# A patch embedding in chunks of 128 features, with four pixel buffers, in front of an attention and mixture-of-experts kernel

**Profile.** The page is one execution under the profiler, slowest core; times in us unless marked ns, Lnnn a source line. Parts: engine busy times, 40 slices in busy tenths (PEclk is TensorE's granted clock), DMA queues, the critical chain, the costliest instruction groups (busy, mean ns, idle before and its releaser), DMA issues.

```text
span 1153.5 us, 31509 instructions
## 1 busy us (share of the span) xinstructions
PE 914.3 (79%) x10696; PEld 790.4 (69%) x10697; DVE 726.1 (63%) x2400; ACT 471.1 (41%) x932; POOL 490.0 (42%) x832
## 2 busy tenths in 40 slices
PE   0688497877889985788898888898629998899985
PEld 0687386766778884677787777787527776777764
DVE  5457566676676674577877888787744444444442
ACT  0113243443443332455555545555414444344442
POOL 4933334334334436335565646565622333322322
PEclk9888555555555565565555565555558999899998
DMA  8645202112100000000000000010032222222221
GB/s 193 164 132 144 73 2 78 46 41 82 45 0 0 0 1 1 2 2 12 28 13 9 30 9 13 9 30 10 24 97 30 30 36 34 34 31 34 34 34 22
DMA packets 30955, 46.41 MB, mean 40 GB/s; under 512 B 5688, under 2 KB 24027, under 8 KB 30883
## 3 DMA queue, kind: packets, MB, share of 16 engines
q1 hardware_dynamic: 19096, 33.16, 10.4%
q0 software_dynamic: 9984, 8.76, 5.2%
q10 hardware_dynamic: 1834, 3.95, 1.3%
HBM read 32.92 MB, written 11.72 MB: 39 GB/s over the span
## 4 chain that ended last, share of the span: by engine, by line
PE 35%; issue 24%; POOL 18%; DVE 13%; DMA 6%; ACT 2%; SPq 1%; POOLq 1%; DVEq 0%; ACTq 0%
PE ps_s L1398 13%; POOL p_lo L582 9%; PE ps_q L1283 6%; PE ps_q L1212 4%; DMA pixT<-in_pixT 3%; POOL routed L641 2%; DVE mpad L1051 2%; PE ps_o L1291 2%; PE ps_q L1411 2%; PE ps_v L1298 2%; DVE x L1161 2%; DVE xs L1170 1%; POOL rstd_s L616 1%; PE ps_a L1327 1%; POOL stream L625 1%
## 5 line engine op out<-in xcount | busy, mean ns | idle before, releaser
L582 POOL TENSOR_TENSOR p_lo<-probs,p_hi 81x243 f16<-81x243 f32 x256 | 164.7, 674 | 184.6 <-ACT probs L741 183.5
L1283 PE MATMUL ps_q<-aT,w_qk 96*128 96x81 f16 x2304 | 169.4, 271 | 41.1 <-DVE aT L994 26.4
L1283 PEld LDWEIGHTS ps_q<-aT,w_qk 96*128 96x128 f16 x2304 | 158.2, 145 | 53.8 <-DVE aT L994 30.3
L1398 PE MATMUL ps_s<-xs,w 97*128 97x128 f16 (+1 forms) x1728 | 160.2, 237 | 28.8 <-issue 17.9
L1398 PEld LDWEIGHTS ps_s<-xs,w 97*128 (+1 forms) x1728 | 127.9, 103 | 62.6 <-issue 39.1
L1174 DVE TENSOR_TENSOR hs<-h,hs 128x384 f16<-128x384 f32 x96 | 53.0, 553 | 126.6 <-ACT hs L802 126.6
L1342 PE MATMUL ps_q<-values,p_hi 81*81 81x33 f16 x768 | 106.8, 220 | 9.4 <-DVE k_low L1037 5.2
L1342 PEld LDWEIGHTS ps_q<-values,p_hi 81*81 81x81 f16 x768 | 101.9, 168 | 14.2 <-issue 6.9
L1344 PE MATMUL ps_q<-values,p_lo 81*81 81x17 f16 x768 | 104.8, 209 | 0.0
L1344 PEld LDWEIGHTS ps_q<-values,p_lo 81*81 81x81 f16 x768 | 99.5, 170 | 0.0
L654 POOL TENSOR_TENSOR tick<-minus_one,eps 1x1 f32<-1x1 f32 x48 | 8.6, 180 | 203.2 <-ACT ys L810 174.9
(11 more groups left out here) (223 smaller groups left out, 2016.6 us busy)
## 6 DMA issues: line engine op xcount, KB each, us to landing
w_whole<-in_e SPq DMA_DIRECT2D x16, 576.0 KB
pix<-in_pix SPq DMA_DIRECT2D x16, 367.5 KB
pixT<-in_pixT SPq DMA_DIRECT2D x16, 367.5 KB, 4.7
picked<-routed SPq DMA_DIRECT2D x48, 97.0 KB, 1.9
w_center<-in_w_center SPq DMA_DIRECT2D x5, 576.0 KB, 11.5
out<-stream SPq DMA_DIRECT2D x4, 486.0 KB
w_qk<-in_qk ACTq DMA_DIRECT2D x2, 576.0 KB
routed<-rows,slot POOLq DMA_INDIRECT x64, 2.6
```

The lines of the kernel that those rows point to most:

```text
L582: last = tt(p_lo[:, p, r], probs[:, r], p_hi[:, p, r], ALU.subtract)
L1283: last = pe.matmul(ps_q[:, (a * GROUPS + g) * SEQ:(a * GROUPS + g + 1) * SEQ], w_qk16[:, block, w, c, a, g, :], aT[:, p, x, c, :], start=( ...
L1398: last = pe.matmul(ps_s[:, 2 * p + half, m * TILE:(m + 1) * TILE], w1[0:k, bass.ds(first + at, 128)], xs[0:k, p, x, c, :], start=(i == 0), ...
```

**Old kernel.**

- time, median of 3 runs: 1153.44 us (1153.13 to 1155.74)
- the profiled execution: 1155.36 us, its span 1153.5 us
- busy TensorE / its weight loads: 914.3 us (79%) / 790.4 us (69%)
- busy VectorE, ScalarE, GpSimd: 726.1 us (63%), 471.1 us (41%), 490.0 us (42%)
- the 16 DMA engines: 46.41 MB, mean 40 GB/s
- DMA in the first five of 40 slices (28.8 us each): 193, 164, 132, 144 and 73 GB/s

**Computes.**

```python
x5 = jnp.concatenate([x] + _shifts(x), axis=-1)          # right, left, down, up
tokens = _patchify(x5, 16)                               # (32, 49, 3840)
mu = jnp.mean(tokens, axis=-1, keepdims=True)
var = jnp.mean(jnp.square(tokens - mu), axis=-1, keepdims=True)
ln = (tokens - mu) * jax.lax.rsqrt(var + 1e-3) * gamma + beta
h = jnp.einsum('bnf,fd->bnd', ln, W) + b                 # (32, 49, 192)
h = jnp.concatenate([h, txt], axis=1)                    # (32, 81, 192)
h = h + attention(layernorm(h))                          # 12 heads
h = h + block(layernorm(h))                              # attention, then top 2 of 8 experts
```

**Modification.** The features go in chunks of 128, six of the patch and two of its surroundings (192, padded with zeros to 256), so that a step has eight matmuls in place of ten. Pixels have four buffers, and products four banks of PSUM. The attention weights are loaded by SyncE behind step 4, the text behind step 7, and small tables behind step 9; before, the text came first, the tables ahead of the pixels and the attention weights after the fold. The fold is done chunk by chunk on ScalarE, GpSimd and VectorE. The beta row is summed by 33 matmuls on TensorE as the weights arrive, and colsum by eight behind step 0, in place of the work on GpSimd. The factors are made in three batches, of 8, 6 and 2 steps, and the results move to the stream in four transfers for each of two queues. Loops of the stage are unrolled, and the intermediate copy of the statistics (mv_k) is gone.

```diff
-CENTER_CHUNKS = CENTER // KC
-FEATURE_CHUNKS = FEATURES // KC
+KE = 128
+CENTER_CHUNKS = CENTER // KE
+HALO_CHUNKS = -(-HALO // KE)
+FEATURE_CHUNKS = CENTER_CHUNKS + HALO_CHUNKS
+DEEP = 4
...
-BEHIND = PAIRS - 3 * BLOCKS
-MOVE_BEHIND = BEHIND + 2
+BATCHES = ((0, 8), (8, 14), (14, 16))
+MOVES = ((0, 6), (6, 10), (10, 14))
+LATE = (14, 16)
...
-            w_center = tmp("w_center", [KC, SHIFTS, CENTER_CHUNKS, DIM])
-            w_halo = tmp("w_halo", [KC, FEATURE_CHUNKS - CENTER_CHUNKS, DIM])
...
-
             w_qk = tmp("w_qk", [KC, BLOCKS, CHUNKS, 2, GROUPS, 128])
             w_v = tmp("w_v", [KC, BLOCKS, CHUNKS, DIM])
             w_p = tmp("w_p", [KC + 1, BLOCKS, CHUNKS, DIM])
+            raw = tmp("raw", [PAIR, PAIRS, DIM])
+            pix = tmp("pix", [PAIR, DEEP, FEATURES])
+            pixT = tmp("pixT", [KE, DEEP, FEATURE_CHUNKS, PAIR])
+            w_fold = tmp("w_fold", [KE, FEATURE_CHUNKS, DIM])
+            w_halo = tmp("w_halo", [KE, HALO_CHUNKS, DIM])
+            w_center = tmp("w_center", [KE, SHIFTS, CENTER_CHUNKS, DIM])
+            w_scaled = tmp("w_scaled", [KE, 2, CENTER_CHUNKS, DIM])
...
-            def load(k, p, known):
-                if known is None or known >= 2:
-
-                    sp.wait_ge(pix_used, k - 1)
-                    sp.wait_ge(emb_ps, k - 1)
-                sp.dma_start(pix[:, p, :], t["pix"][k]).then_inc(pix_in[p], 16)
+            for k in range(PAIRS):
+                p = k % DEEP
+                if k >= DEEP:
+                    sp.wait_ge(emb_ps, k - DEEP + 1)
                 sp.dma_start(pixT[:, p, :, :], t["pixT"][k]).then_inc(pixT_in[p], 16)
-
-            for name, tile in (("affine", affine), ("gate", w_gate), ("before", before), ("iota", iota),
...
-                move(sp, pair * 2, 0, moved_late[0], 2)
+                if k >= DEEP:
+                    sp.wait_ge(pix_used, k - DEEP + 1)
+                sp.dma_start(pix[0:KC, p, :], t["pix"][k, 0:KC]).then_inc(pix_in[p], 16)
+                sp.dma_start(pix[KC:PAIR, p, :], t["pix"][k, KC:PAIR]).then_inc(pix_in[p], 16)
+                if k == 4:
+                    for b in range(BLOCKS):
+                        sp.dma_start(w_qk[:, b], t["qk"][b]).then_inc(attn_in, 16)
+                        sp.dma_start(w_v[:, b], t["v"][b]).then_inc(attn_in, 16)
+                        sp.dma_start(w_p[0:KC, b], t["p"][b, 0:KC]).then_inc(attn_in, 16)
+                        sp.dma_start(w_p[KC:KC + 1, b], t["p"][b, KC:KC + 1]).then_inc(attn_in, 16)
+                if k == 7:
+                    sp.dma_start(stream[PATCHES:SEQ, :, :], t["txt"]).then_inc(text_in, 16)
+                if k == 9:
+                    for name, tile in (("affine", affine), ("gate", w_gate), ("before", before), ("iota", iota),
+                                       ("region", region), ("dest", dest), ("padding", padding), ("jota", jota)):
+                        sp.dma_start(tile[:], t[name]).then_inc(route_in, 16)
+            for first, last in MOVES:
+                move(sp, first, last, 0, emb_moved[0])
+            move(sp, *LATE, 0, moved_late[0])
...
-            for s in (3, 4):
-                pool.wait_ge(shift_in[s], 16)
...
-
+            pool.wait_ge(shift_in[3], 16)
+            nc.gpsimd.tensor_tensor(w_scaled[:, 1], w_center[:, 3],
+                                    gain[:, shift_chunk(3, 0):shift_chunk(4, 0)].unsqueeze(2)
+                                    .to_broadcast([KE, CENTER_CHUNKS, DIM]), ALU.mult).then_inc(scaled_pool, 1)
             pool.wait_ge(halo_in, 16)
             n = SHIFTS * CENTER_CHUNKS
             nc.gpsimd.tensor_tensor(w_fold[:, CENTER_CHUNKS:, :], w_halo[:, :, :],
-                                    gain[:, n:n + 2].unsqueeze(2).to_broadcast([KC, 2, DIM]), ALU.mult)\
-                .then_inc(scaled_pool, 1)
...
-                nc.gpsimd.tensor_tensor(total[:, 0:n], total_of, total_by, ALU.add).then_inc(offset_step, 1)
+                                    gain[:, n:n + HALO_CHUNKS].unsqueeze(2).to_broadcast([KE, HALO_CHUNKS, DIM]),
+                                    ALU.mult).then_inc(scaled_pool, 1)
 
...
-            act.wait_ge(folded, 1)
-            for b in range(BLOCKS):
-                act.dma_start(w_qk[:, b], t["qk"][b]).then_inc(attn_in, 16)
-                act.dma_start(w_v[:, b], t["v"][b]).then_inc(attn_in, 16)
-                act.dma_start(w_p[:, b], t["p"][b]).then_inc(attn_in, 16)
-
-            def stage(k, p):
+            act.wait_ge(small_in, 48)
+            act.wait_ge(shift_in[0], 16)
+            for c in range(CENTER_CHUNKS):
+                at = shift_chunk(0, c)
+                nc.scalar.activation(w_scaled[:, 0, c], w_center[:, 0, c], ACT.Copy, scale=gain[:, at:at + 1])\
+                    .then_inc(scaled_act, 1)
+
+            def stage(k):
 
                 act.wait_ge(emb_ps, k + 1)
-                nc.scalar.copy(raw[:, k, :], (ps_q, ps_a)[p][0:PAIR, 0:DIM]).then_inc(emb_raw, 1)
-
-            with act.Fori(0, BEHIND // 2) as pair:
-                stage(pair * 2, 0)
-                stage(pair * 2 + 1, 1)
+                nc.scalar.copy(raw[:, k, :], embedded(k)).then_inc(emb_raw, 1)
+
+            for k in range(3):
+                stage(k)
             act.wait_ge(sums_ps, 1)
             nc.scalar.copy(colsum[:, :], ps_v[0:PAIR, 0:DIM]).then_inc(sums_out, 1)
             nc.scalar.copy(bias_all[:, :], ps_v[0:PAIR, DIM:2 * DIM]).then_inc(sums_out, 1)
-
+            for k in range(3, 9):
+                stage(k)
             act.wait_ge(attn_in, ATTN_LOADS)
             weights = [(b, whole, parts) for b in range(BLOCKS)
                        for whole, parts in ((w_qk, w_qk16), (w_v, w_v16), (w_p, w_p16))]
             for i, (b, whole, parts) in enumerate(weights):
-                stage(BEHIND + i, i % 2)
                 nc.scalar.activation(whole[:, b], whole[:, b], ACT.Copy, scale=A_SCALE).then_inc(whole_scaled, 1)
                 act.wait_ge(whole_scaled, i + 1)
                 nc.scalar.copy(parts[:, b, 0], whole[:, b]).then_inc(w_hi_ready, 1)
-                if BEHIND + i >= MOVE_BEHIND:
-                    move(act, BEHIND + i - MOVE_BEHIND, 1, emb_moved[1])
-            with act.Fori((PAIRS - MOVE_BEHIND) // 2, PAIRS // 2) as pair:
-                move(act, pair * 2, 1, moved_late[1], 2)
+                stage(9 + i)
+            stage(15)
+            for first, last in MOVES:
+                move(act, first, last, 1, emb_moved[1])
+            move(act, *LATE, 1, moved_late[1])
 
...
-            dve.wait_ge(shift_in[0], 16)
-            then(nc.vector.tensor_tensor(w_scaled[:, 0], w_center[:, 0], gain[:, 0:CENTER_CHUNKS].unsqueeze(2)
-                                         .to_broadcast([KC, CENTER_CHUNKS, DIM]), ALU.mult))
-            for s in (1, 2):
+            stt = nc.vector.scalar_tensor_tensor
+
+            def add_shift(s, to, of, done):
                 dve.wait_ge(shift_in[s], 16)
                 for c in range(CENTER_CHUNKS):
-                    at = s * CENTER_CHUNKS + c
-                    last = nc.vector.scalar_tensor_tensor(out=w_scaled[:, 0, c], in0=w_center[:, s, c],
...
-                tile = pix[:, p, :]
+                    at = shift_chunk(s, c)
+                    if s == 1:
+                        dve.wait_ge(scaled_act, c + 1)
+                    stt(out=to[:, c], in0=w_center[:, s, c], scalar=gain[:, at:at + 1], in1=of[:, c],
+                        op0=ALU.mult, op1=ALU.add).then_inc(done, 1)
+
+            add_shift(1, w_scaled[:, 0], w_scaled[:, 0], summed)
+            dve.wait_ge(scaled_pool, 1)
+            add_shift(4, w_scaled[:, 1], w_scaled[:, 1], summed)
+            dve.wait_ge(summed, 2 * CENTER_CHUNKS)
+            nc.vector.tensor_tensor(w_scaled[:, 0], w_scaled[:, 0], w_scaled[:, 1], ALU.add).then_inc(summed, 1)
+            dve.wait_ge(summed, 2 * CENTER_CHUNKS + 1)
+            add_shift(2, w_fold, w_scaled[:, 0], folded)
+
+            def statistics(k):
+
+                p = k % 2
+                dve.wait_ge(pix_in[k % DEEP], 32 * (k // DEEP + 1))
+                tile = pix[:, k % DEEP, :]
...
+                dve.wait_ge(dve_step, base + 2)
+                nc.vector.bn_aggr(mv[:, k, 0], bn_c[:, p, :]).then_inc(dve_step, 1)
+                dve.wait_ge(dve_step, base + 3)
+                nc.vector.bn_aggr(mv[:, k, 1], bn_h[:, p, :]).then_inc(dve_step, 1)
                 dve.wait_ge(dve_step, base + 4)
                 dve.wait_ge(pix_used, k + 1)
-                if known is None or known >= 1:
-                    nc.vector.tensor_copy(mv[:, k - 1], mv_k[:, 1 - p]).then_inc(dve_step, 1)
-                nc.vector.bn_aggr(mv_k[:, p, 0], bn_c[:, p, :]).then_inc(dve_step, 1)
-                nc.vector.bn_aggr(mv_k[:, p, 1], bn_h[:, p, :]).then_inc(dve_step, 1)
-                nc.vector.bn_aggr(mv_k[:, p, 2], bn_e[:, p, :]).then_inc(dve_step, 1)
+                nc.vector.bn_aggr(mv[:, k, 2], bn_e[:, p, :]).then_inc(dve_step, 1)
```

(222 more changed lines are left out.)

1 line of the change is left out of this document (removed).

**Predicted.** DMA or VectorE should set the pace before attention: last pixels at 80 to 90 us plus a tail of about 16 start attention near 105 in place of 129.55, so 1153.4 - 24 = 1129 us, between 1119 and 1140.

**Outcome.** Change in run time: -2.4%.

The changed kernel takes 1126.88 us (median of 4 runs, 1125.58 to 1128.01) against 1153.85 us before: a ratio of 0.9763 with a 95% interval of 0.9746 to 0.9781, 27 us or 2.4% faster. The profiled execution took 1127.65 us, its span is 1125.8 us.

The account below looks back on a forecast made before the run.

Parts of the forecast that it names:

- The main cause: Pixel loading: two buffers make a load wait for the matmul that frees them; four remove that wait.
- The last pixels: End of pixel loading: about 18.3 MB at 213 to 237 GB/s takes 77 to 86 us, landing at 80 to 90.
- The start of attention: First large matmuls of attention: at about 105 us in place of 129.55.
- The rate of the weights: Loads before the last pixels: 3.1 MB of embedding weights counted within 18.3 MB, all at 213 to 237 GB/s.
- VectorE was forecast to end: Before attention: fold ending near 25 us, 16 x 2.7, two batches of factors and some finishing end at 83 to 90.
- A product: Matmul step of eight chunks: 2.8 us by the fast row (3.50 x 0.8), below the DMA and VectorE pace.
- The 41 extra matmuls: Sums on TensorE: the matmuls lie mostly under the arrival of weights.
- The tail: Last pixels to attention: about 16 us for statistics, factors, finishing, the move and first norm; 14 before from last product.
- All behind: Everything after attention starts: shifts unchanged, so 1153.4 - 24 = 1129 us.
- The rival: TensorE at low clock: steps of 5.3 us, sums and steps end near 121, time about 1159; chance of slower 0.03.

**Why the predicted time held while steps of it missed.**

The time was forecast at 1129 us and came out at 1126.88. The main cause is the one that was forecast: before, a load of pixels waited until the product of two steps earlier had freed its buffer, so that loads and products took turns and DMA stood idle almost half of the time. With loads that run ahead, DMA is busy 93% at 214 GB/s from 20 to 80 us, where it was 55% at 153 GB/s from 29 to 108 us. A step takes 3.9 us in place of 5.4, and the last product ends at 82.1 us in place of 115.3. The buffers are the largest part of it. Put alone into the kernel before, they brought it to 1134.9 us, 19 us less (ratio 0.9833). In the changed kernel with chunks of 96 they are worth 14 us, and with chunks of 128, 9 to 12.

- Only the buffers were named as what sets the pace free. That was too narrow: chunks of 128 have a part of their own. In the changed kernel with two buffers they are worth 9 us (ratio 0.9866 in place of 0.9944): the first product starts 4.9 us earlier, and the 16 steps take 71.7 us in place of 76.0. With four buffers they are worth 4 to 6 us; the first product again starts 4.9 us earlier, but the steps are no faster (61.7 us in place of 61.0). With two buffers and chunks of 96, the rest of the change is worth 6 us.
- The last pixels were forecast to land at 80 to 90 us, by rates of 213 to 237 GB/s. They had landed by about 79.5 us: the last product began at 79.3, and DMA has little to do after 80. The start of attention had been worked out from about 89 us, so pixels came some 9 us earlier than that. The rate of the weights was mis-sized: into 128 partitions they came at 398 GB/s from 5 to 13 us, where loads into 96 partitions had come at 256 from 8 to 14 us in the kernel before. The Trainium skill ("SBUF — State Buffer", section on the DMA port swizzle) says that a transfer's bandwidth depends on how many memory ports its partitions reach. By the port table there, 96 partitions put eight on each port of one half and four on each of the other, so that they would take as long as 128: 398 x 0.75 = 299 GB/s, an estimate from that page. With chunks of 96 the changed kernel measured 267 in the same stretch, so the direction agrees and the loss is larger.
- VectorE was forecast to end at 83 to 90 us, from a fold that ends near 25 us and 2.7 us of work for each step. Its last statistics ended at 87.4 us, inside the range, but by luck: the fold ended at 18.6 us, VectorE was busy for 44.5 us from there on, where the sum has 58 to 65, and it waited 22.7 us for pixels, which the sum doesn't have. DMA set its pace until 74.6 us; from there to the end VectorE stood on the chain itself.
- A product was forecast at 2.8 us and took 2.6 in full stretches. The 41 extra matmuls did not lie wholly under the arrival of the weights: they ran from 6.7 to 20.4 us and then for 2.6 us more, and the first product waited for TensorE, as the fold had ended at 18.6. TensorE later waited 11.0 us for transposed pixels, so its own delay was made up for. But the load of the fifth pixels waited for the first product to free a buffer (23.2 us), and DMA was busy 50% from 22 to 24 us; what that cost was not isolated.
- The tail was forecast at 16 us from the last pixels to attention. It took 27, from 79.5 to 106.2 us; this is the step that failed most. On the chain, VectorE's work after the last pixels took 16 us alone, the transfer behind it 6.2, and the first norm with what leads to the first large matmuls 4.4. When the last pixels landed, VectorE was behind: it still had the statistics of two steps, the factors of the third batch and eleven results to finish. One of its multiply-adds took 2.95 us in place of 0.4, as a GpSimd operation ran beside it. And attention waited 5.3 us for a transfer of results that VectorE finishes at the end, where before VectorE went from its last result to attention without a wait. In the kernel before with four buffers alone, the time from the last product to attention was 16.0 us; in every version of the changed one that was profiled, 22 to 24. It was 21.8 us even with two buffers and chunks of 96, where the last product ended only at 100.7 us, so pixels that come early are not its main cause: it came with what else was changed, most likely the new order at the end; the forecast had taken the tail over from the kernel before with 2 us more. A part of that order is read from the programs: before, attention waited for the results of the first four steps to be moved, and in the changed kernel for those of fourteen. Making it wait for ten cut the wait to 2.9 us, but the time of that version (1127.1 us) can't be told from that of the changed kernel. A wait for four again, two batches, and GpSimd's splitting at another time were not tried, so how the extra time divides stays open.
- Two misses cancelled, by luck: pixels some 9 us earlier than the sum had them, a tail 11 us longer, and so a start of attention at 106.2 us where 105 was forecast.
- All behind was forecast to shift unchanged. From the start of attention to the end, the span had 1024.0 us before and 1019.6 after. Over the profiled versions this time lies between 1019.6 and 1024.6, so the 4 us that the start of attention doesn't explain are within what it varies by. No cause for them was found.
- The rival, a TensorE at its low clock throughout, did not come about. The granted clock was 1.00, the upper of its two levels, from 5 to 36 us and again from 60 to 80. In between it fell, to 0.76 on average from 40 to 60 us, after TensorE had waited 2.9 us for pixels and again when it waited 5.3; one product took 4.5 us and one 5.44.

The multiply-add that was held up, from the timelines of VectorE and GpSimd in the changed kernel:

```profile
81.68 2.95 DVE L886 SCALAR_TENSOR_TENSOR raw<-colsum,stat,raw 98x192 f32<-98x192 f32 x1
```
```profile
81.34 3.08 POOL L537 TENSOR_TENSOR w_qk<-w_qk 96x1536 f16<-96x1536 f32 x1
```

It began behind the GpSimd operation and ended 0.2 us after it. The Trainium skill ("SBUF — State Buffer", section "Who interferes with whom") says of the port pair that VectorE and GpSimd share that "it's an exclusive lock"; this row agrees.

**What to carry to other kernels.**

Where a loop alternates in the chain between a load and the work that frees its buffer, read the DMA share of that stretch: at 55% there was time to win. Two remedies can draw on the same time: in the changed kernel more buffers gained 14 us alone, larger chunks 9, and both together 18 to 21. When a loader is set free, look at which engine is behind when the last load lands, and at what the next stage waits for first: 10 of 33 us were given back there. A sum can come out right by two errors of opposite sign, so check the times of its steps, not only the end.

**What the runs showed of the hardware that was not expected.**

Loads into 128 partitions ran at 398 GB/s from 5 to 13 us in the changed kernel, and into 96 at 267 when it was given chunks of 96 and at 256 (8 to 14 us) in the kernel before, with the DMA share near 1 in all three. And small tables can hold up the queue behind them. In the changed kernel the loads of step 9 were issued at 44.5 us, and those of step 10 at 58.5, though the product that frees their buffer had ended at 46.2: two of the eight small tables between them took SyncE 6.91 and 3.24 us to issue (its timeline: start us, us, instruction):

```profile
44.53 0.29 SPq L440 DMA_DIRECT2D pix<-in_pix  x1
...
45.54 6.91 SPq L452 DMA_DIRECT2D before<-in_before  x1
52.50 3.24 SPq L452 DMA_DIRECT2D iota<-in_iota  x1
...
58.46 0.35 SPq L436 DMA_DIRECT2D pixT<-in_pixT  x1
```

From 50 to 60 us DMA was busy 69% at 157 GB/s, so some time was probably lost; how much is not known, as a later place for the tables was not tried. In the kernel before, the same two tables took 8.29 and 2.17 us to issue, ahead of the first pixels, whose loads were issued at 19.5 us; in the changed kernel that was at 5.1.
